# Turning the gated product of an expert layer by DMA instead of on TensorE

### What is the reference?

```python
# L0_cond: 64 sequences, 64 time steps, a state q, p of 512 values each
def _derivative(q, p, drive, coupling, bias):
    i_couple = jnp.tanh(q) @ coupling.T
    dq = q - q ** 3 / 3.0 - p + drive + i_couple + bias
    dp = EPSILON * (q + ALPHA - BETA * p)
    return (dq, dp)
# four derivatives per time step (RK4), clip to +-20; all q of all steps go on: 4096 tokens x 512

# L0_ffn: C = 512, H = 352, 8 experts, 2 per token
y, g = jnp.split(xf @ shared_gw.T, 2, axis=-1)          # shared part, 704 wide
shared = jax.nn.silu(g) * y @ shared_dw.T
scores = jax.nn.sigmoid(xf @ gate_w.T)
_, topk_idx = jax.lax.top_k(scores + gate_bias, 2)      # weights w from the scores, normalized
for e in range(8):
    g_e, u_e = jnp.split(xf @ up_w[e].T, 2, axis=-1)
    h = jax.nn.silu(g_e) * u_e
    out = out + h @ down_w[e].T * we[:, None]
return x + shared + out
```

### What was edited?

For the first 114 jobs VectorE writes the product into the PSUM bank that held the transposes. ScalarE and VectorE split it there, token by token, into two f16 halves of 384 columns each in one of two buffers, and one DMA turns both halves (128 x 768) into `ht`. The pieces move: the split's leading half goes to the stage of the Silu (i = 1, 3, 5, 7), the rest to i = 2, 3, 6, 7, the DMA's issue to i = 2, 4, 6 and the start of the next tile; the down matmuls keep their place and wait for the DMA. The 22 tail jobs keep PE's transposes.

```diff
+            def halves_turned(pos, j):
+                n = pos.jobs(j)
+                sp.wait_ge(s["hts_rdy"], n + 1)
+                if n:
+                    sp.wait_ge(s["y_mm"], n)
+                sp.dma_start_transpose(ht[:].rearrange("p a k t -> p (a k) t"),
+                                       halves[n % 2][:].rearrange("p a h -> p (a h)")).then_inc(s["ht_in"], 16)
...
# SyncE, tile_part
+                if pos.tile > XTILE:
+                    halves_turned(pos, -1)
...
+                    if ffn and i in (2, 4):
+                        halves_turned(pos, i // 2 - 1)
+                    if experts and i == 6:
+                        halves_turned(pos, 2)
...
# ScalarE
             def hidden_lead(pos, j):
-                act.wait_ge(s["ht_mm"], pos.jobs(j) + 1)
-                act.activation(ht[:, 0], ps_t[:], ACT.Copy).then_inc(s["hth_rdy"], 1)
+                n = pos.jobs(j)
+                act.wait_ge(s["h_rdy"], n + 1)
+                act.activation(halves[n % 2][:, 0], padded, ACT.Copy).then_inc(s["hth_rdy"], 1)
...
-                    if ffn and i in (2, 4):
-                        hidden_lead(pos, i // 2 - 1)
...
+                    if ffn and i == 3 or experts and i == 7:
+                        hidden_lead(pos, i // 2)
...
+                    if ffn and i == 1 or experts and i == 5:
+                        hidden_lead(pos, i // 2)
...
# VectorE
+                stt(hid if last else prod, ps_u[:, 0:H], SH / (SW * SX), hid if last else gate_out[pos.jobs(j) % 2],
+                    ALU.mult, ALU.mult).then_inc(s["h_rdy"], 1)
...
+                tt(halves[n % 2][:, 1], padded, halves[n % 2][:, 0], ALU.subtract).then_inc(s["hts_rdy"], 1)
...
+                    if ffn and i == 2 or experts and i == 6:
+                        hidden_rest(pos, i // 2 - 1)
                     if chain:
                         next_state(pos, i)
...
-                    if ffn and i in (2, 4):
-                        hidden_rest(pos, i // 2 - 1)
...
+                    if ffn and i == 3 or experts and i == 7:
+                        hidden_rest(pos, i // 2)
                     if chain:
                         tanh_rest(pos, i)
...
# PE
             def down_of(pos, j, weights, first=True, final=True):
-                pe.wait_ge(s["hts_rdy"], pos.jobs(j) + 1)
+                n = pos.jobs(j)
+                if n < TURNED:
+                    pe.wait_ge(s["ht_in"], 16 * (n + 1))
+                else:
+                    pe.wait_ge(s["hts_rdy"], n + 1)
...
-                        turn_of(pos, 0)
...
-                        turn_of(pos, 1)
...
-                        turn_of(pos, 2)
...
-                        turn_of(pos, 3)
```

### Where does the old version spend its time?

The page is one execution under the profiler, slowest core; times in us unless marked ns, Lnnn a source line. Parts: engine busy times, 40 slices in busy tenths (PEclk is TensorE's granted clock), DMA queues, the critical chain, the costliest instruction groups (busy, mean ns, idle before and its releaser), DMA issues.

```text
span 1386.0 us, 45976 instructions
## 1 busy us (share of the span) xinstructions
PE 1230.2 (89%) x17700; PEld 879.6 (63%) x17700; DVE 1068.4 (77%) x3018; ACT 641.0 (46%) x1662; POOL 838.6 (61%) x1004
## 2 busy tenths in 40 slices
PE   3676667768999999999999999999999999989996
PEld 3555555555677676767676767677777777645553
DVE  7898898898888897889787888888888888631111
ACT  4655555554444544444444544444544454312221
POOL 5666767676666656665666675766666665542222
PEclk9898888899999999999999999999999999999999
DMA  7332324122433334343434343434344334355554
GB/s 250 128 93 93 116 88 131 36 55 55 79 79 63 79 58 94 52 90 58 86 61 94 63 92 54 94 63 89 68 78 78 72 75 64 85 154 83 86 83 62
DMA packets 172357, 117.19 MB, mean 85 GB/s; under 512 B 136112, under 2 KB 144432, under 8 KB 170864
## 3 DMA queue, kind: packets, MB, share of 16 engines
q1 hardware_dynamic: 156016, 76.16, 24.7%
q0 software_dynamic: 16128, 38.09, 13.7%
HBM read 39.95 MB, written 47.00 MB: 63 GB/s over the span
## 4 chain that ended last, share of the span: by engine, by line
PE 58%; DVE 22%; issue 6%; POOL 6%; ACT 6%; DMA 1%; SPq 0%; POOLq 0%; DVEq 0%
PE ps_g L1071 14%; PE ps_u L1071 14%; PE ps_y L1085 10%; PE ps_rk L1047 6%; PE ps_rk L1052 6%; PE ps_rk L1048 6%; POOL expert_rows L539 2%; DVE tanh L760 2%; DVE th L810 2%; DVE arena L319 2%; PE ps_t L1078 2%; DVE q L785 2%; DVE tanh L747 2%; DVE base L766 2%; ACT th L610 1%
## 5 line engine op out<-in xcount | busy, mean ns | idle before, releaser
L1047 PE MATMUL ps_rk<-th,cw 128*128 128x64 f16 x4096 | 282.3, 195 | 99.2 <-ACT th L610 87.8
L1047 PEld LDWEIGHTS ps_rk<-th,cw 128*128 128x128 f16 x4096 | 262.6, 99 | 118.3 <-ACT th L610 96.2
L1085 PE MATMUL ps_y<-arena,ht 128*128 (+3 forms) x1224 | 293.3, 385 | 1.8 <-DVE ht L953 1.6
L1048 PE MATMUL ps_rk<-th,cw 128*128 128x64 f16 x4096 | 282.0, 195 | 0.0
L1071 PE MATMUL ps_g<-arena 128*128 x864 | 261.2, 315 | 12.5 <-issue 6.3
L512 POOL TENSOR_TENSOR vel<-q,p 128x256 f32<-128x256 f32 x256 | 229.2, 895 | 60.5 <-DVE q L785 44.6
L523 POOL TENSOR_TENSOR p<-p,vel 128x256 f32<-128x256 f32 x192 | 143.7, 748 | 196.3 <-DVE base L766 119.0
L1048 PEld LDWEIGHTS ps_rk<-th,cw 128*128 128x128 f16 x4096 | 257.2, 99 | 6.4
L1071 PE MATMUL ps_u<-arena 128*128 x864 | 261.0, 315 | 0.0
L1071 PE MATMUL ps_g<-arena,qp 128*128 128x352 f16 x768 | 233.8, 317 | 0.0
L1071 PE MATMUL ps_u<-arena,qp 128*128 128x352 f16 x768 | 233.4, 317 | 0.0
(11 more groups left out here) (138 smaller groups left out, 2281.0 us busy)
## 6 DMA issues: line engine op xcount, KB each, us to landing
arena<-in_up SPq DMA_DIRECT2D x10, 1408.0 KB, 7.5
result<-res SPq DMA_DIRECT2D x33, 256.0 KB, 2.0
drv<-in_drive SPq DMA_DIRECT2D x64, 128.0 KB, 2.2
res<-in_rows SPq DMA_DIRECT2D x32, 256.0 KB, 3.7
arena<-in_down SPq DMA_DIRECT2D x20, 256.0 KB, 5.1
arena<-in_down SPq DMA_DIRECT2D x10, 192.0 KB, 6.1
arena<-expert_rows SPq DMA_TRANSPOSE x72, 4.1
tok<-expert_rows SPq DMA_DIRECT2D x72, 0.5 KB, 1.8
```

The source lines that it names most:

```text
L1047: mm(ps_rk[:, o], lo, th[:, 0, k], start=o == k == 0, stop=False)
L1048: mm(ps_rk[:, o], hi, th[:, 0, k], start=False, stop=False)
L1085: last = mm(ps_y[:], ht[0:hn, a, k], weights(hn, b, UP + k * N, N), start=first and k == 0 and a == b, stop=final and k == len(HK) - 1 and ...
```

### How fast was the old version?

| | |
|---|---|
| median of 3 runs | 1386.59 us (1384.61 to 1389.38) |
| profiled execution | 1387.69 us, span 1386.0 us, granted clock 0.967 |
| busy share of the span | PE 89%, VectorE 77%, GpSimd 61%, ScalarE 46% |
| busy in 60 to 300 us (240 us) | PE 171.81, VectorE 214.33, GpSimd 167.44, ScalarE 139.19 |
| busy in 500 to 700 us (200 us) | PE 194.98, VectorE 169.05, GpSimd 130.49, ScalarE 95.69 |
| busy in 1200 to 1386 us (186 us) | PE 162.44, VectorE 41.28, GpSimd 52.47, ScalarE 41.82 |
| chain that ended last | PE 58%, VectorE 22%, issue 6%, GpSimd 6%, ScalarE 6%, DMA 1% |

### Did it help?

Run time went up by 1.8%.

The changed kernel took 1411.39 us (median of 4 runs, 1410.52 to 1417.06) against 1386.84 us for the kernel before, measured beside it. The ratio is 1.0185, with a 95% interval of 1.0153 to 1.0217: slower, by about 24.5 us.

The account below looks back on a forecast made before the run. The prediction took PE to set the pace in most stages; 27 us from removed transposes plus a few microseconds of old idle time made about 30 us of gain, giving 1358 us, range 1335 to 1390 us.

Parts of the forecast that it names:

- PE as the pace-maker: In most stages of two followed tiles PE sets the pace: down matmuls 1.94 us, transposes 0.39 us, then the recurrence's matmuls.
- 0.39 us on half of the jobs and 0.15 us on the others, 27 us: Gain from transposes taken off PE, counted over 100 jobs outside the first seven tiles; at most 44 us for all 114.
- The 32.5 us: PE's idle time for the gated product before 93 jobs' transposes; half was expected to come back as waits for the tanh.
- both splitting operations are kept: ScalarE and VectorE keep splits of 0.48 and 0.55 us per job; one before the tanh may cost ScalarE's queue 0.1 us.
- The strongest way to the other side: Turns queue behind loads and row scatters, 1.5 us late in two of four jobs per tile: 75 us, about 1430 us.
- 5 us of room and 1 us of margin: From split to down matmuls, one up-projection and one recurrence, some 5 us; the turn fits with about 1 us to spare.
- the similar ones: Existing DMA turns used to estimate the new one: the state's lands in 3.2 us, the expert rows' in 4.1 us.
- the early tiles: The 14 jobs of the first seven tiles, where VectorE is busier than PE, were said to give little.
- the remark that VectorE holds some stages: Where PE does not set the pace VectorE does, and PE's transposes cost less since PE then waited for the tanh anyway.

### Why was the prediction wrong?

The prediction was 1358 us (1335 to 1390 us), the measured time 1411.39 us, slower by 24.5 us (1.0185, 1.0153 to 1.0217).

**The main cause.** VectorE's rest of the split, 0.54 us per job, was moved out of a gap in which VectorE waits for ScalarE's tanh. For the first and third job of a tile it now stands in front of the next state, for the second and fourth in front of the rest of the tanh. Both lie on the loop of the recurrence. With the turning DMAs left out, the kernel took 1415.1 us in the new order and 1388.6 us with that one operation put back: 26.5 us, beside a loss of 24.5 us. Putting it back for the second and fourth job alone gave 1393.5 us, so those two carry 21.6 us of it; moving it for the first and third job in the kernel before cost 5 us. Falls of PE's clock are contained in these sums: in the profiled executions nine tiles of 1.1 us each in the slowest of these kernels, five of 1.6 us with two jobs put back, three of 1.7 us with all of them. So 26.5 us and 24.5 us are not the same sum, and their nearness is in part chance. In the changed kernel itself, between the two profiled executions, the recurrence from tile 10 to 31 is 20.9 us longer. Some 12.6 us of it are the eleven even tiles, 1.15 us each, and those are as long with no turns at all (37.0 and 36.9 us): that is the order, less what the missing transposes save. The other 8.4 us are three tiles with a late turn. The tail is 2.8 us longer, and why stays open.

**The step that failed first: PE as the pace-maker.** The prediction took the chain of waits, where the down matmuls, the transposes and the recurrence's matmuls follow one another, as proof that PE sets the pace in most stages, and counted 0.39 us on half of the jobs and 0.15 us on the others, 27 us. With the transposes gone, no turns and VectorE's old order the kernel took 1388.6 us against 1387.4 us: nothing was gained. Its fastest execution, which was profiled, shows where the freed time went. PE was busy 30 us less (1200.2 us against 1230.2 us) and idle 23 us longer: its wait for the tanh grew by 46.8 us (134.6 us against 87.8 us), and its wait of 22.5 us for the gated product was gone. Ordinary tiles were 0.2 us (even) and 0.6 us (odd) shorter, some 9 us over tiles 10 to 31, of which three falls of the clock took 5 us back. This execution was 7 us faster than the profiled one of the kernel before; eight of ten were not, and no trace shows where they lost it. The 32.5 us that the prediction took for PE's idle time before the transposes are 9.0 us of PE and 23.4 us of its weight load, which runs beside it. In the kernel before PE was busy 195 of 200 us, but in stages 0, 2, 3, 4 and 6 the next state began 0.5 to 1.9 us later than PE's matmuls of the stage had ended (medians over tiles 10 to 31; in stages 1 and 5 it followed within 0.1 us, and in stage 7 within 0.3 us): two paths of nearly the same length ran side by side, and the chain showed one.

**The step that was left out: where VectorE's operation went.** The prediction said that both splitting operations are kept, and priced only ScalarE's, at 0.1 us in two stages. The diff shows VectorE's in front of the next state. Its price was to be read from the trace of before: VectorE's idle 0.28 us behind the split, and the 0.8 us by which it came late to the next state after PE had ended, say that the old place was free and the new one is not. ScalarE's moved half cost less than the 0.1 us: the tanh starts 0.03 us after the next state has ended in seven stages, as before, and 0.10 us after it in stage 0 (medians over tiles 10 to 31).

**The strongest way to the other side** was named as late turns, 50 x 1.5 us of PE waits, 1430 us. The direction came true; the mechanism made up some 8 us of the loss, and the named 75 us did not come. Of the prediction's 5 us of room and 1 us of margin nothing was left. The turn does take longer than was read from the similar ones: from its issue to the down matmuls that wait for it, 4.6 us (median of the first jobs of tiles 10 to 31) in place of 3.2 to 4.1 us. The room was 3.3 us and not 5 us: PE waits 1.3 us (median) for the turn, but for one job of four. And this wait is hidden, because the loop was waiting elsewhere: ordinary tiles take 36.9 and 37.2 us without turns (the odd ones where the clock did not fall), 37.0 and 37.2 us with them. It shows in tiles 12, 20 and 28, which are some 8 us longer together. The chain that ended last, in tile 12 (start, us, what):

```profile
482.83 0.48 DVE halves L985
483.32 6.09 DMA ht<-halves
489.55 4.00 PE ps_y L1124 x9
```

The turn took 6.09 us there, and the nine down matmuls behind it 4.00 us in place of 1.94 us, because the clock had fallen meanwhile. What sets these three tiles apart stands in the trace's record of DMA packets: of the 22 first turns of tiles 10 to 31 only these three had a packet of 16 KB from the instruction queue (q8) start while they were under way, 2.7 to 4.1 us after their issue. Their turns took 6.0 to 6.2 us up to the down matmuls, the others 3.9 to 4.9 us. No run moved that packet, so it is a coincidence in time and not shown as the cause. Two stretches of the same kernel (length, busy time of PE, PEld, VectorE, ScalarE and GpSimd, then granted clock, DMA share and GB/s):

```profile
488.60:495.40 6.80, 5.85 (x48) 3.40 (x49) 3.92 (x13) 1.86 (x6) 2.37 (x3) 0.50 0.46 56
495.40:500.00 4.60, 4.60 (x64) 3.37 (x62) 3.12 (x11) 1.85 (x5) 2.57 (x4) 1.00 0.10 21
```

**What the turn really costs** is that it asks for an early split. Putting VectorE's operation back and keeping the turns gave 1493.0 us, 104 us more than the same order without turns. The change is one trade in two parts: a latency of 4.6 us in place of 0.39 us of PE's time, paid for by moving the split into VectorE's loop. For a full 128x128 transpose the Trainium skill, "VectorE: DVE Perf Modes", section "Rules for kernel authors", says to use TensorE if the result may land in PSUM, and the DMA otherwise. This case agrees, though the loss came mainly through the moved split: with PE at 0.39 us per job in a place where it had time, the kernel took 1386.8 us, with the DMA 1411.4 us.

**Right** were the early tiles, which give little (0.7 us over the first ten), and the remark that VectorE holds some stages; it held five of eight.

### What carries over to other kernels?

An engine that is busy 97% of a stretch can still have time: ask at the closing point of the loop which input came last, and by how much, before counting its freed work as gain. In a loop over several engines that each work in order, an operation is free where its engine waits for another one, and costs up to its full length in front of what the loop waits for; when a change moves one, read the gap that it leaves and the place it goes to. A DMA in place of an engine's operation has to be judged with its whole latency, and with everything that must be done earlier to make room for it.

### What was not expected of the hardware?

PE's clock fell when PE was made to wait. In the kernel before it stayed at the higher level, 2.4 GHz, from tile 9 to 31. With the transposes gone PE waits longer for the tanh at the end of stage 3: 0.77 us in the odd tiles of the kernel before, 2.0 to 2.3 us in the kernels without transposes and with no late turn. There the clock stood at 1.2 GHz for 3.4 us in stage 4 of some of these tiles, three to nine of eleven, and of no even tile, where the wait was about 1 us. Each fall cost 1.1 us in the kernel with nine of them, 1.6 and 1.7 us in those with five and three. Transposes whose removal saved no time had kept this wait short. In the changed kernel, whose late turns also shorten it (0.7 us in the odd tiles), the clock fell at none of these places. The Trainium skill, "TensorE: Matmul & The Clock Gate", section "HAM oscillation — how this bites in real kernels", describes falls of the clock that come with waits for DMA between groups of matmuls. Tile 12 of the changed kernel, behind its turn of 6.09 us, is such a case; in the kernels without transposes the wait was for another engine. Whether the packet of the instruction queue is what slowed the turns of tiles 12, 20 and 28, eight tiles apart, stays open.
